# Token-shift mixes of groups 1 and 2 built from a token difference, with steps moved between engines, in a fused RWKV-style block

## The edit

- xt holds half of the normed input (ScalarE copies with scale 0.5); the factors 0.25, 2 and 0.5 in relu, square and the gate's tanh are dropped, and a second small tensor of half mu is made. The factor 0.5 of w_o moves into the denominator of attention.
- For j = 1 (on VectorE) and j = 2 (on GpSimd) a step "diff" writes xt minus the shifted xt into mix_r. VectorE then makes both mixes as mu times the difference plus the shifted xt. ScalarE's steps prev_k and prev_r of these two groups, of two instructions each, are gone. The ring tile of the transpose is free after the copy, not after the mix.
- In group 0 ScalarE's part of mix_k reads xt and comes in halves; before it read the PSUM tile ahead of the copy.
- The orders of all engines are rewritten: 18 warm matmuls instead of 27, the layer norm of group 1 on VectorE and of group 2 on ScalarE, w_low of fk, fr, fv moved to GpSimd, of q and g to VectorE, and many smaller moves.

The core of the diff, with the first lines of each list of steps:

```diff
-warm:12 turn:0 warm:8 ffn_k:0a ffn_k:0b warm:7 turn:1 ffn_r:0 ffn_v:0a ffn_v:0b turn:2 ffn_k:1 ffn_r:1 ffn_v:1
-b_turn:0 turn:3 ffn_k:2 q:0 g:0 g:1 q:1 ffn_r:2 k:0 k:1 ffn_v:2 ffn_k:3 ffn_r:3 v:0 scores:0 k:2 g:2 q:2 k:3 state:0
-within:0 scores:1 across:0 ffn_v:3 g:3 q:3 v:1 v:2 v:3 state:1 within:1 q:4 scores:2 across:1 k:4 k:5 state:2 within:2
+warm:6 turn:0 warm:12 ffn_k:0a ffn_k:0b turn:1 ffn_r:0 ffn_v:0a ffn_v:0b turn:2 ffn_k:1 ffn_r:1 ffn_v:1 b_turn:0
+turn:3 q:0 ffn_k:2 g:0 g:1 q:1 ffn_r:2 k:0 ffn_v:2 ffn_r:3 k:1 k:2 g:2 q:2 v:0 ffn_k:3 k:3 v:1 state:0 scores:0
+ffn_v:3 within:0 scores:1 across:0 q:3 g:3 v:2 state:1 within:1 scores:2 across:1 q:4 v:3 state:2 within:2 scores:3
+across:2 k:4 q:5 project:0 k:5 q:6 v:4 state:3 within:3 scores:4 across:3 k:6 project:1 scores:5 state:4 within:4 k:7
...
-w_high:fk rests:0 prev_k:0 w_high:fr decays:0 turned:0 w_high:fv relu:0a prev_r:0 norm:1 relu:0b square:0b turned:1
-prev_k:1 prev_r:1 ffn_gate:0 w_high:k w_high:q turned:2 prev_k:2 relu:1 square:1 prev_r:2 ffn_gate:1 b_norm:0
-mix_k_high:2 w_high:g x_high:0 turned:3 prev_k:3 prev_r:3 q_neg:0 relu:2 mix_r_high:2 square:2 q_exp:0 gates:0
-square_high:2 mix_r_high:3 gates:1 q_neg:1 mix_k_high:3 q_exp:1 k_neg:0 ffn_gate:2 k_exp:0 w_high:v k_neg:1 k_exp:1
...
+rests:0 w_high:fk turned:0 prev_k:0a w_high:fr prev_k:0b prev_r:0 relu:0a turned:1 relu:0b square:0b ffn_gate:0 norm:2
+w_high:k turned:2 w_high:q relu:1 square:1 w_high:g b_norm:0 ffn_gate:1 decays:0 x_high:0 mix_k_high:2 turned:3
+prev_k:3 prev_r:3 q_neg:0 mix_r_high:2 q_exp:0 relu:2 gates:0 square:2 mix_r_high:3 w_high:fv gates:1 q_neg:1
+square_high:2 w_high:v q_exp:1 k_neg:0 ffn_gate:2 k_exp:0 mix_k_high:3 x_high:1 w_high:o k_neg:1 ffn_gate:3 k_exp:1
+k_neg:2 gates:2 k_exp:2 q_neg:2 q_exp:2 values:0 relu:3 square:3 k_neg:3 k_exp:3 square_high:3 b_norm:2 values:1
...
-stats:0a stats:0b moments:0 norm:0a norm:0b w_low:fk mix_k:0a mix_k:0b stats:1 moments:1 stats:2 square:0a moments:2
-mix_r:0a w_low:fr mix_r:0b gammas:0 norm:2 w_low:fv mix_k:1 mix_r:1 ffn_out:0a stats:3 ffn_out:0b residual:0b
-moments:3 b_stats:0a b_stats:0b b_moments:0 norm:3 mix_k:2 mix_r:2 ffn_out:1 residual:1 mix_k_low:2 b_stats:1
-first_low:0 b_moments:1 mix_k:3 mix_r:3 powers:0 w_low:k q_phi:0 mix_r_low:2 b_norm:1 q_decay:0 b_flip:1 square_low:2
...
+stats:0a stats:0b moments:0 norm:0a norm:0b mix_k:0a stats:1 moments:1 mix_k:0b mix_r:0a mix_r:0b norm:1 square:0a
+stats:2 moments:2 diff:1 mix_k:1 mix_r:1 ffn_out:0a ffn_out:0b b_stats:0a stats:3 b_stats:0b moments:3 b_moments:0
+w_low:q mix_k:2 w_low:g norm:3 mix_r:2 first_low:0 ffn_out:1 mix_k:3 mix_r:3 b_stats:1 gammas:0 b_moments:1 q_phi:0
+w_low:k b_norm:1 b_flip:1 powers:0 mix_r_low:3 q_phi:1 k_phi:0 k_flip:0 ffn_out:2 mix_k_low:3 k_phi:1 b_stats:2
...
-rstd:0 rstd:1 rstd:2 residual:0a rstd:3 b_rstd:0 w_low:q w_low:g b_rstd:1 mix_k_low:3 mix_r_low:3 w_low:v b_rstd:2
-square_low:3 s_decay:1 s_decay:2 k_decay:1 residual:3 q_decay:2 b_rstd:3 x_low:2 q_decay:3 s_decay:3 s_decay:4
...
+rstd:0 w_low:fk w_low:fr rstd:1 rstd:2 residual:0a residual:0b diff:2 b_rstd:0 rstd:3 mix_k_low:2 residual:1
+mix_r_low:2 b_rstd:1 w_low:fv square_low:2 w_low:v x_low:1 residual:2 q_decay:0 q_decay:1 w_low:o b_rstd:2 k_decay:0
+square_low:3 k_decay:1 s_decay:1 residual:3 s_decay:2 q_decay:2 b_rstd:3 x_low:2 s_decay:3 k_decay:2 s_decay:4
...
+DIFF = {j for step, j, *_ in listed(POOL_ORDER) | listed(DVE_ORDER) if step == "diff"}
...
-        rest = sb("rest", [P, 2 * KT])
-        restr, restk = rest[:, 0:KT], rest[:, KT:2 * KT]
+        shares = sb("shares", [P, 2, 2 * KT])
+        mu = {"r": small[:, 0:KT], "k": small[:, KT:2 * KT]}
+        rest = {"r": shares[:, 0, 0:KT], "k": shares[:, 0, KT:2 * KT]}
+        half_mu = {"r": shares[:, 1, 0:KT], "k": shares[:, 1, KT:2 * KT]}
...
+        def released(before, *m):
+
+            if before == "state":
+                return s_S, min(2 * m[0] + 2, 2 * NC - 1)
+            if before == "turn":
+                return (s_turned if m[0] in DIFF else s_mix[MIXED_LAST[m[0]]]), done(*m)
+            return last_reader[before], done(*m) if before in halved else m[0] + 1
+
...
+        def free_mix(eng, m, j):
+
+            if 2 <= j < 2 + DIRECT[m]:
+                eng.wait_ge(*filled("ffn_" + m, j - 2))
+            elif j >= 2:
+                eng.wait_ge(s_mixl[m], done(split_before(m, j - 2)))
...
+        def difference(eng, j):
+
+            g, _ = group(j)
+            eng.wait_ge(s_turned, done(j))
+            eng.wait_ge(s_const, 10)
+            free_mix(eng, "r", j)
+            if len([i for i in DIFF if i < j]):
+                eng.wait_ge(s_diff, len([i for i in DIFF if i < j]))
+            eng.tensor_tensor(mix["r"][j % 2][:, :, :], xt[:, :, 1 + g * GT:1 + (g + 1) * GT], xt[:, :, g * GT:(g + 1) * GT],
+                              ALU.subtract).then_inc(s_diff, 1)
 
...
-                act.activation(rest[:, :], small[:, 0:2 * KT], ACT.Copy, bias=1.0, scale=-1.0).then_inc(s_rest, 1)
+                act.activation(shares[:, 0, :], small[:, 0:2 * KT], ACT.Copy, bias=1.0, scale=-1.0).then_inc(s_rest, 1)
+                act.activation(shares[:, 1, :], small[:, 0:2 * KT], ACT.Copy, scale=0.5).then_inc(s_rest, 1)
 
             def turned(j, half=None):
                 g, _ = group(j)
                 k = parts(half)
                 act.wait_ge(*filled("turn", j))
-                if j == 0:
-                    act.wait_ge(s_mix["k"], done(0))
                 if j >= NG:
                     for m in "kr":
-                        act.wait_ge(s_prev[m], done(j - 3))
+                        act.wait_ge(s_mix[m], done(j - 3))
                 act.activation(xt[:, k, 1 + g * GT:1 + (g + 1) * GT], tile("turn", j)[:, :].rearrange("p (k t) -> p k t", k=KT)[:, k, :],
-                               ACT.Copy).then_inc(s_turned, worth(half))
+                               ACT.Copy, scale=0.5).then_inc(s_turned, worth(half))
 
             def previous(m, j, half=None):
 
                 g, _ = group(j)
-                share = restk if m == "k" else restr
-                act.wait_ge(*(filled("turn", 0) if m == "k" and j == 0 else (s_turned, done(j, half))))
+                act.wait_ge(s_turned, done(j, half))
                 act.wait_ge(s_rest, 1)
-                act.wait_ge(s_const, 11)
-                if 2 <= j < 2 + DIRECT[m]:
-                    act.wait_ge(*filled("ffn_" + m, j - 2))
-                elif j >= 2:
-                    act.wait_ge(s_mixl[m], done(split_before(m, j - 2)))
+                act.wait_ge(s_const, 10)
+                free_mix(act, m, j)
                 for k in range(KT)[parts(half)]:
-                    if j or m == "r":
-                        last = act.activation(mix[m][j % 2][:, k, :], xt[:, k, g * GT:(g + 1) * GT], ACT.Copy, scale=share[:, k:k + 1])
-                    else:
-                        last = act.activation(mix[m][0][:, k, 1:GT], tile("turn", 0)[:, k * GT:(k + 1) * GT - 1], ACT.Copy, scale=share[:, k:k + 1])
+                    last = act.activation(mix[m][j % 2][:, k, :], xt[:, k, g * GT:(g + 1) * GT], ACT.Copy, scale=rest[m][:, k:k + 1])
                 last.then_inc(s_prev[m], worth(half))
...
             def mixing(m, j, half=None):
 
                 g, _ = group(j)
-                mu = muk if m == "k" else mur
-                if j or m == "r":
-                    dve.wait_ge(s_turned, done(j))
-                dve.wait_ge(s_prev[m], done(j, half))
+                dve.wait_ge(s_turned, done(j))
                 dve.wait_ge(s_small, 16)
+                dve.wait_ge(s_rest, 2)
+                if j in DIFF:
+                    dve.wait_ge(s_diff, len([i for i in DIFF if i <= j]))
+                    if m == "k":
+                        free_mix(dve, "k", j)
+                    else:
+                        dve.wait_ge(s_mix["k"], done(j))
+                    for k in range(KT)[parts(half)]:
+                        last = dve.scalar_tensor_tensor(mix[m][j % 2][:, k, :], mix["r"][j % 2][:, k, :], mu[m][:, k:k + 1],
+                                                        xt[:, k, g * GT:(g + 1) * GT], ALU.mult, ALU.add)
+                    last.then_inc(s_mix[m], worth(half))
+                    return
+                dve.wait_ge(s_prev[m], done(j, half) - 2 * len([i for i in DIFF if i < j]))
                 for k in range(KT)[parts(half)]:
-                    last = dve.scalar_tensor_tensor(mix[m][j % 2][:, k, :], tile("turn", j)[:, k * GT:(k + 1) * GT], mu[:, k:k + 1],
+                    last = dve.scalar_tensor_tensor(mix[m][j % 2][:, k, :], tile("turn", j)[:, k * GT:(k + 1) * GT], half_mu[m][:, k:k + 1],
                                                     mix[m][j % 2][:, k, :], ALU.mult, ALU.add)
```

(85 more changed lines are left out.)

36 lines of the change are left out of this document (12 added, 24 removed).

## The program it belongs to

```python
def ffn(x, W_r, W_k, W_v, mu_r, mu_k):
    x_prev = concat([zeros, x[:, :-1]], axis=1)          # the token before
    xr = mu_r * x + (1.0 - mu_r) * x_prev
    xk = mu_k * x + (1.0 - mu_k) * x_prev
    return sigmoid(xr @ W_r.T) * (square(relu(xk @ W_k.T)) @ W_v.T)

def attn(x):                                             # 8 heads of 64, decay gamma per head
    q, k, v = phi(x @ W_Q.T), phi(x @ W_K.T), x @ W_V.T  # phi = elu + 1
    S = gamma * S + k v^T;  z = gamma * z + k            # a scan over the tokens
    return ((q S) / (q z + eps) * sigmoid(x @ W_g.T + b)) @ W_O.T

x = x + 0.5 * ffn(layernorm(x))
x = x + attn(layernorm(x))
x = x + 0.5 * ffn(layernorm(x))                          # the same ffn weights
```

## Where the time went without the edit

| | value |
|---|---|
| time, median of 3 runs | 135.57 us (135.47 to 135.69) |
| profiled execution, its own time | 135.7 us |
| span of the slowest core in it | 133.9 us (all cores 133.5 to 133.9) |
| TensorE matmul busy (PE) | 127.2 us, 95% |
| VectorE busy (DVE) | 108.4 us, 81% |
| ScalarE busy (ACT) | 96.2 us, 72% |
| GpSimd busy (POOL) | 68.9 us, 51% |
| granted TensorE clock, mean by core | 0.995 to 1.0 |

### Its profile

How to read it: one execution, slowest core, us unless ns; L and a number is a source line. 1 busy time by engine, 2 the same in 40 slices (tenths; PEclk the granted TensorE clock), 3 DMA queues, 4 the chain that set the end, 5 groups by cost and what they waited for, 6 DMA issues and landing times.

```text
span 133.9 us, 4714 instructions; the slowest of 8 cores (133.5 to 133.9 us)
## 1 busy us (share of the span) xinstructions
PE 127.2 (95%) x1786; PEld 118.0 (88%) x1786; DVE 108.4 (81%) x251; ACT 96.2 (72%) x195; POOL 68.9 (51%) x104
## 2 busy tenths in 40 slices
PE   6896998999999999999999999999999999999990
PEld 6896885999998999879999899799979899999980
DVE  0759897999799969916899858979989995888972
ACT  3279999999899690798546536593969728989930
POOL 5206059540870455982785297539829296224320
PEclk9999999999999999999999999999999999999999
DMA  3799910000204202352213520261202000000413
GB/s 128 181 272 339 359 56 7 2 0 0 62 21 98 64 0 66 78 146 54 59 41 79 139 71 2 64 163 39 62 17 69 2 5 0 0 5 0 155 43 118
DMA packets 10678, 10.27 MB, mean 77 GB/s; under 512 B 1312, under 2 KB 9248, under 8 KB 10656
## 3 DMA queue, kind: packets, MB, share of 16 engines
q1 hardware_dynamic: 10368, 9.84, 25.8%
q10 hardware_dynamic: 288, 0.14, 0.4%
HBM read 4.47 MB, written 1.05 MB: 41 GB/s over the span
## 4 chain that ended last, share of the span: by engine, by line
PE 79%; ACT 2%; DVE 1%; issue 1%; ACTq 0%; DVEq 0%
PE ring L1000 63%; PE ps_num L1174 4%; PE ring L1196 3%; PE ps_qk L1136 3%; PE ps_num L1146 3%; PE ring L1036 2%; ACT xn_b L577 1%; PE ring L1205 1%; DVE fout L854 1%; ACT mix_r L628 1%; DVE X L471 0%; ACT fout L670 0%; ACT ksq L657 0%; ACTq L623 0%; DVEq L852 0%
## 5 line engine op out<-in xcount | busy, mean ns | idle before, releaser
L546 POOL TENSOR_TENSOR Sd<-S,power 128x260 f32<-128x260 f32 x14 | 9.5, 679 | 13.7 <-DVE S L921 13.7
L788 DVE BATCH_NORM_STATS2 bn<-X 128x6 f32<-128x256 f32 x24 | 9.0, 414 | 3.2 <-DMA X<-x 3.0
L493 POOL TENSOR_TENSOR yl<-yg,yh 128x512 fp32r<-128x512 f32 (+1 forms) x6 | 7.3, 1212 | 5.2 <-ACT yh L729 5.2
L535 POOL TENSOR_TENSOR rs<-ve,m_half 128x2 f32<-128x2 f32 x12 | 8.4, 699 | 2.8 <-DVE ve L798 1.9
L533 POOL TENSOR_TENSOR ve<-mv,ln_eps 128x2 f32<-128x2 f32 x10 | 2.0, 195 | 14.7 <-DVE mv L794 14.4
L691 ACT ACTIVATE ex_k<-ring 128x512 f32<-128x512 f32 x8 | 4.8, 595 | 6.5 <-PE ring L1000 6.3
L1024 PE MATMUL ps_num<-blank 128*128 128x128 f32 x54 | 8.2, 318 | 1.1 <-DVE blank L744 1.1
L921 DVE TENSOR_TENSOR S<-Sd,ring 128x260 f32<-128x260 f32 x14 | 5.9, 420 | 4.0 <-POOL Sd L546 3.2
L708 ACT ACTIVATE gate<-ring,half_b 128x256 f32<-128x256 f32 x16 | 6.6, 470 | 3.5 <-PE ring L1000 3.3
L1024 PEld LDWEIGHTS ps_num<-blank 128*128 128x128 f32 x54 | 7.9, 233 | 1.1 <-DVE blank L744 1.1
L896 DVE STREAM_TRANSPOSE raw_<-phi_k 128x512 f32<-128x512 f32 x8 | 8.6, 1092 | 0.1
(11 more groups left out here) (156 smaller groups left out, 444.8 us busy)
## 6 DMA issues: line engine op xcount, KB each, us to landing
kt<-raw_ SPq DMA_DIRECT2D x16, 128.0 KB, 2.6
yt<-raw_ SPq DMA_DIRECT2D x24, 64.0 KB, 2.1
out<-X SPq DMA_DIRECT2D x8, 128.0 KB, 2.1
X<-x SPq DMA_DIRECT2D x3, 256.0 KB, 7.1
xn_f<-xn_f SPq DMA_DIRECT2D x12, 64.0 KB, 2.4
phi_k<-w_k SPq DMA_DIRECT2D x1, 512.0 KB, 8.0
phi_q<-w_q SPq DMA_DIRECT2D x1, 512.0 KB, 10.1
qd<-w_v SPq DMA_DIRECT2D x1, 512.0 KB, 10.3
```

The lines of the kernel that those rows point to most:

```text
L493: eng.tensor_tensor(in_blocks(yl[c % 2], half), yg[:, :, cols_of(half)].rearrange("p n (d t) -> p n d t", t=ROWS), in_blocks(yh[c % 2], ha ...
L535: pool.tensor_tensor(rs[:, at_, :], ve[:, at_, :], m_half[:, :], ALU.pow).then_inc(s_rstd[key], 1)
L546: pool.tensor_tensor(Sd[:, :, :], S[n % STATES][:, :, :], power[:, :, HALF:HALF + 1].to_broadcast((P, PT, V1)), ALU.mult).then_inc(s_Sd, 1)
L788: last = dve.bn_stats(bn[:, at_, z, :], X[:, Z * g + z, :])
```

## Forecast, written ahead of the run

TensorE was taken to bound the kernel, hardly stopping after 24 us. Of 2.14 us of earlier waits about 0.7 would be won and kept: 135.57 - 0.7 = 134.9 us, 8 in 10 between 133.8 and 136.0.

## Timing with the edit

The kernel now needs 11.3% more time.

The changed kernel takes 151.0 us (median of 4 runs, 149.83 to 151.9) and the kernel before 135.56 us; the ratio is 1.113, 95% interval 1.105 to 1.122. In some executions, whatever the kernel, two or more cores run at a mean granted clock near 0.83 and take longer; times and ratios here leave out the executions that this lengthened, and where too few are left, single cores with a mean clock of 0.96 or more are compared. The profiled execution of the changed kernel took 151.9 us, with spans of 145.2 to 150.1 us on the eight cores; before they were 133.5 to 133.9.

The account below looks back on a forecast made before the run.

Parts of the forecast that it names:

- TensorE's stream behind the front: TensorE's work after the first 24 us: it hardly stops, busy 80.00 of 80.00 us between 40 and 120 us.
- The strongest way to the slower side: After 24 us, reordered steps make TensorE wait for VectorE or GpSimd over 1.2 us: about 136.1 us; slower outcome 0.20.
- What the difference costs: Differences for groups 1 and 2: about 0.7 us on VectorE, 1.2 on GpSimd, against 4.0 us saved on ScalarE.
- The front would end 0.6 to 0.8 us earlier: Before 24 us: second layer norm's transpose near 22.8 to 23.0, not 23.61 us; about 0.7 us won and kept.
- 2.14 us of waits: TensorE before 24 us: 1.07 for group 1's norm, 0.40 for its mix_r, 0.67 for the second layer norm's first tile.

Follow-up runs that it names:

- five steps moved: Changed kernel with VectorE's second layer norm of group 1 and scans ahead of w_low:k, q_decay:3 ahead of gated:0, warm matmuls 12, 8, 7 as before: 149.0 us, ratio 1.100.

## Review

### Why the prediction was wrong

The prediction was 134.9 us, 8 in 10 between 133.8 and 136.0; measured were 151.0 against 135.6.

- *TensorE's stream behind the front has no slack, so the time moves by its start or by new holes.* This held. The loss is made of holes: on the slowest core TensorE's idle time went from 6.7 to 16.8 us of the span, and its busy time rose by 6.1 us, of which an estimated 5.1 us (a mean clock of 0.966 over 150.1 us) since it worked at half clock behind the holes.
- *The strongest way to the slower side was put at 1.2 us of new waits.* This is the step that failed. On the slowest core the waits behind the front were 7.8 us, and the clock behind them cost those 5.1 us. I took the steps' durations from the kernel before as fixed, whatever ran beside them, and left the clock out of the price of a hole.
- *What the difference costs.* The subtractions took 0.69 us on VectorE and 1.04 on GpSimd, near the 0.7 and 1.2 forecast. Missed was what they can do to the mixes: made from a difference, a mix reads two operands in SBUF instead of one in PSUM and one in SBUF, and where it meets a GpSimd instruction that reads SBUF it stands still. With the differences alone in the old lists the kernel took 143.5 us against 136.0 (ratio 1.054); with group 2's mixes made from the PSUM tile again 136.8 (1.008); with both differences kept and GpSimd's remainders of three weights filled with zeros instead of subtracted, 138.0 (1.017). So 5.0 of 7.4 us go with GpSimd's subtractions, and the rows show how: the two instructions of group 2's mix took 2.92 us beside the subtraction and 0.88 beside the fill. This cost belongs to the old lists: in the changed kernel no mix made from a difference took over 0.88 us, so it is no part of the 15.4 us.
- *The front would end 0.6 to 0.8 us earlier, out of 2.14 us of waits.* Of these, 0.40 us was idle time of the weight load alone: the matmuls before it ran until 16.87 us, when the transpose of group 2 began, so 1.74 us was there to win. And the front ended later: the second layer norm's transpose started at 24.85 us, not at 22.8 to 23.0. The first ffn_k started only at 12.12 us, as 12 warm matmuls behind an idle TensorE took 5.1 us instead of the 1.95 that 8 took before. But with the old number of warm matmuls put back that ffn_k started at 8.97 us on one core and the transpose still at 25.04, so the warm matmuls are not what set it; what did was not isolated. On the slowest core GpSimd's small power step (rs), which the norm ahead of that transpose needs, took 1.62 us (0.69 elsewhere) beside VectorE's remainder of w_q, which the change had moved there; no run took this apart.

The main cause of the measured outcome is the rewritten lists of steps, not the difference: with the two differences taken out of them, cores with a mean clock of 0.96 or more took 148.4 us in the mean, against 147.1 in the changed kernel and 133.5 to 133.9 before. On the slowest core they leave TensorE with three idle stretches of 1.8 to 2.7 us, each with the granted clock at 0.83 over the 10 us around. The stretches weigh more than the clock: two cores with a mean clock of 1.000 and 0.999 still took 143.6 and 144.6 us, about 10 us above the kernel before. How much of this is VectorE standing for GpSimd, whose busy time rose from 68.9 to 90.4 us, is shown in part: with zeros for its remainders of weights the first stretch went, four scans took 0.80 us and not 3.98, and cores with a mean clock of 0.96 or more took 143.9 us in the mean, 3.2 us less (one execution took 146.0 us, 5 us less). The second stretch shows the same thing at another pair (2.17 us where GpSimd came first, 0.64 where VectorE did, on two cores of one execution); with VectorE's step there put ahead of its neighbour, the neighbour stood instead (1.55 us for 0.69), and 1.57 us of idle time stayed on six of eight cores. The third, 1.77 us near 112 us, ended for nothing that the profile shows. No run took away the 10 us between 146.0 and 135.6, and why the lists cost them is not shown: with the steps at the first two stretches moved and the old warm matmuls the kernel still took 149.0 us. That part stays open.

### What to carry to other kernels

Before moving work from ScalarE or from a PSUM operand to VectorE and GpSimd, count VectorE's instructions that can stand beside a long GpSimd instruction: those with two SBUF operands, and here also the layer norm, which reads one tensor in SBUF and writes to SBUF (1.82 us for 0.73). Each can take as long as that GpSimd instruction, whatever its own size. Where TensorE has no slack, price an idle stretch of about 2 us at its length at least, and at up to nearly twice that, since half clock followed such stretches on some cores and not on others. A set of step lists in which these meetings were avoided is part of the kernel; a local saving that shifts them can cost more than it saves.

### What the runs showed of the hardware

- VectorE instructions with two SBUF operands and GpSimd instructions that read SBUF waited for each other for whole instructions: a scan of 64 elements took 2.41 us beside a subtraction of 2.37 (0.26 alone), two mixes 2.92 us (0.88), and the other way round GpSimd's k_decay took 1.59 us (1.05) when VectorE was first. Instructions that read PSUM and SBUF were not held up: with the scans moved earlier, a phi_q at 36.58 us beside GpSimd's remainder of w_v (2.86 us) took 0.68 us, its usual time. The Trainium skill, SBUF — State Buffer, section "SBUF: two separate sides", says that whichever of a VectorE instruction with two SBUF inputs and a GpSimd instruction that reads SBUF starts first has the shared ports for the whole instruction, and the other blocks; the traces agree with it, and so does the fill that read nothing and let a mix take its 0.88 us.
- Behind the idle stretches of 2.72, 2.08 and 1.77 us on the slowest core TensorE ran for about 3 us at half the granted clock (1.05 us for four matmuls that take 0.64), which cost about 1.7 us of work each (0.17 of 10 us). The length of a stretch did not settle it: behind one of 2.17 us on core 1 of the same profile, and one of 2.12 us with five steps moved, such groups of matmuls took 0.63 to 0.74 us at once, and that last core kept a mean clock of 1.000. The two levels are the 1.2 and 2.4 GHz of the Trainium skill, TensorE: Matmul & The Clock Gate, section "What's actually happening"; in the rows such groups of four start 0.85 us apart at the lower level and 0.48 at the full one, a ratio of 1.8.
- The spans of the cores came apart with the stalls: in the profiled executions they lie within 0.4 us before (within 1.3 us in any execution) and within 4.9 us after. The order in which VectorE and GpSimd meet differs from core to core, as the pair with 2.17 and 0.64 us shows; that this is the whole reason is not shown.
